# The last stage with fp16 parts instead of 4-byte ones, pairs of tiles, and rows finished by ScalarE and GpSimd

## The edit

- All parts in the last stage's matmuls (weights high and low, rows high and low) are fp16 instead of 4-byte fp32r; weights are scaled by 16 and rows by 32 through the exponentials' biases. The dense path is now taken only if |s|, |t| are at most 4 (was 40) and each column of W has a squared sum of at most 4; otherwise the kernel walks the edges.
- The blocks go through 5 slots of two tiles each. ScalarE rounds and VectorE subtracts a pair in one instruction; tile 0 is alone. Weighing stays one instruction per tile.
- Table rows: ScalarE scales a row in place and then rounds it; the low part is a plain difference, by VectorE for the first three rows and by GpSimd for the others.
- Rows of finished groups but the last: ScalarE scales, sums, squares and normalises (four passes of a row), GpSimd adds the residual and makes the inverse deviation, VectorE keeps the reciprocal and one small instruction for the variances.
- In the first group the late pieces of the exponentials come every 4 tiles instead of every 2.

```diff
-SPAN = 40.0
+SPAN = 4.0
+W_NORM = 2.0
+WEIGHT_SCALE = 16.0
+ROW_SCALE = 32.0
...
+        scale = SPAN / W_NORM ** 2
+        nc.vector.scalar_tensor_tensor(out=self.squares[:], in0=self.w1[:, 0, 0:D], scalar=scale, in1=self.w1[:, 0, 0:D],
+                                       op0=ALU.mult, op1=ALU.mult).then_inc(self.squared, 1)
+        nc.vector.scalar_tensor_tensor(out=self.junk, in0=self.w1[:, 1, 0:D], scalar=scale, in1=self.w1[:, 1, 0:D],
+                                       op0=ALU.mult, op1=ALU.mult).then_inc(self.squared, 1)
+        dve.wait_ge(self.squared, 2)
+        nc.vector.tensor_tensor(self.squares[:], self.squares[:], self.junk, ALU.add).then_inc(self.squared, 1)
+        dve.wait_ge(self.squared, 3)
...
+            pe.wait_ge(weights.squared, 3)
+            nc.tensor.matmul(tp[0:1, 0, P:P + D], c["ones"][:], weights.squares[:], start=True, stop=True)
...
-            nc.vector.tensor_reduce(wide[:, 0:1], tp[0:1, 0, 0:P], AX.X, ALU.max).then_inc(st_ends, 1)
+            nc.vector.tensor_reduce(wide[:, 0:1], tp[0:1, 0, 0:P + D], AX.X, ALU.max).then_inc(st_ends, 1)
...
-    slots = 4
+    slots = 5
+    units = [(0,)] + [(t, t + 1) for t in range(1, TILES, 2)]
+    UNITS = len(units)
+    assert TILES % 2 == 1 and UNITS % slots == 0
...
-        high, low = sb("d_rows_high", [P, TILES, HT], F32R), sb("d_rows_low", [P, TILES, HT], F32R)
+        high = sb("d_rows_high", [P, TILES, HT], F16)
+        wgt = sb("d_weights", [P, slots, 2, cols])
+        low = sb("d_rows_low", [P, TILES, HT], F16)
...
-        wgt, wh, wl = sb("d_weights", [P, slots, cols]), sb("d_weights_high", [P, slots, cols], F32R), \
-            sb("d_weights_low", [P, slots, cols], F32R)
-
-        rd, rs = sb("d_rweights", [P, GROUP]), sb("d_rstd", [P, GROUP])
-        stats, mv, ve = sb("d_stats", [P, nc.vector.BN_STATS_DIM]), sb("d_mv", [P, GROUP, 2]), sb("d_var_eps", [P, GROUP])
+        wh, wl = (sb(f"d_weights_{s}", [P, slots, 2, cols], F16) for s in ("high", "low"))
...
-        KEEP = 1
-        FINISH = 4
-        APART = 4
-        THREES = 20
+        KEEP, INVERT, SCALE, SUM, SQUARE, VARIANCE, NORMAL, AT_ONCE = 2, 5, 6, 8, 10, 13, 15, 4
+        SPREAD_EVERY, SPREAD_LATER = 4, 4
...
+        def in_unit(t):
+
+            return (t + 1) // 2, (t + 1) % 2
+
+        def weights_of(which, t):
+            u, k = in_unit(t)
+            return which[:, u % slots, k]
+
+        def unit_of(which, u):
+            return which[:, u % slots] if len(units[u]) == 2 else which[:, u % slots, 1]
+
+        def free_unit(eng, sem, J, u, per_tile=False):
+
+            if u >= slots:
+                done = units[u - slots][-1] + 1 if per_tile else u - slots + 1
+                eng.wait_ge(sem, J * (TILES if per_tile else UNITS) + done)
+            elif not isinstance(J, int) or J >= 1:
+                back = u - slots + UNITS
+                done = units[back][-1] + 1 - TILES if per_tile else back + 1 - UNITS
+                eng.wait_ge(sem, J * (TILES if per_tile else UNITS) + done)
...
+            def variances(J):
+
+                dve.wait_ge(squared, J * GROUP + GROUP)
+                nc.vector.tensor_scalar(ve[:], squares[:], 1.0 / D, EPS, ALU.mult, ALU.add).then_inc(var_ready, GROUP)
...
-                    nc.vector.scalar_tensor_tensor(out=low[:, m, :], in0=staged[m // GROUP % 2][:, m % GROUP, :],
-                                                   scalar=t_scale[:, m:m + 1], in1=high[:, m, :], op0=ALU.mult,
-                                                   op1=ALU.subtract).then_inc(low_ready, 1)
+                    nc.vector.tensor_tensor(low[:, m, :], staged[m // GROUP % 2][:, m % GROUP, :], high[:, m, :],
+                                            ALU.subtract).then_inc(low_ready, 1)
...
-                def weights_low(J, t):
-                    dve.wait_ge(rounded, J * TILES + t + 1)
-
-                    free_block(dve, used, J, t)
-                    nc.vector.tensor_tensor(wl[:, slot(t), :], wgt[:, slot(t), :], wh[:, slot(t), :],
-                                            ALU.subtract).then_inc(split, 1)
+                def weights_low(J, u):
+                    dve.wait_ge(rounded, J * UNITS + u + 1)
+
+                    free_unit(dve, used, J, u, per_tile=True)
+                    nc.vector.tensor_tensor(unit_of(wl, u), unit_of(wgt, u), unit_of(wh, u), ALU.subtract).then_inc(split, 1)
 
                 def body(J, finish):
 
                     dve.wait_ge(s_ready, spreads if finish else FIRST)
-                    for t in range(TILES):
-                        if finish and t == FINISH:
+                    for u, tiles in enumerate(units):
+                        if finish and u == INVERT:
                             invert(J - 1)
-                        weigh(J, t)
-                        if not finish and t == 0:
-                            for m in range(ROWS_AHEAD - 1):
-                                rows_low(m)
-                            weights_low(J, 0)
-                        if t >= (1 if finish else 2):
-                            weights_low(J, t - 1)
-                        if not finish:
-                            if t + ROWS_AHEAD < TILES and (t + ROWS_AHEAD) % GROUP == 0:
-                                set_ones((t + ROWS_AHEAD) // GROUP)
-                            if t + ROWS_AHEAD - 1 < TILES:
-                                rows_low(t + ROWS_AHEAD - 1)
-
-                        r, late = divmod(t - FINISH - 2, APART)
-                        if finish and late == 0 and 0 <= r < GROUP:
-                            add_and_stats(J - 1, r)
-                        if finish and late == 2 and 0 <= r < GROUP:
-                            normalise(J - 1, r)
-                    weights_low(J, TILES - 1)
+                        for t in tiles:
+                            weigh(J, t)
+                            if not finish and t == 0:
+                                for m in range(ROWS_AHEAD - 1):
+                                    rows_low(m)
+                            if not finish:
+                                if t + ROWS_AHEAD < TILES and (t + ROWS_AHEAD) % GROUP == 0:
+                                    set_ones((t + ROWS_AHEAD) // GROUP)
+                            if not finish and t == 0:
+                                weights_low(J, 0)
+                        if u >= (1 if finish else 2):
+                            weights_low(J, u - 1)
+                        if finish and u == VARIANCE:
+                            variances(J - 1)
+                    weights_low(J, UNITS - 1)
...
-                                 scale=-(1.0 - ALPHA)).then_inc(s_ready, 1)
+                                 bias=c["scales"][:, 0:1], scale=-(1.0 - ALPHA)).then_inc(s_ready, 1)
...
-                    nc.scalar.activation(high[:, m, :], staged[m // GROUP % 2][:, m % GROUP, :], ACT.Copy,
-                                         scale=t_scale[:, m:m + 1]).then_inc(high_ready, 1)
+                    row = staged[m // GROUP % 2][:, m % GROUP, :]
+                    nc.scalar.activation(row, row, ACT.Copy, scale=t_scale[:, m:m + 1]).then_inc(rows_scaled, 1)
+                    act.wait_ge(rows_scaled, m + 1)
+                    nc.scalar.copy(high[:, m, :], row).then_inc(high_ready, 1)
...
-                def round_high(J, t):
-                    act.wait_ge(weighted, J * TILES + t + 1)
-
-                    free_block(act, used, J, t)
-                    nc.scalar.copy(wh[:, slot(t), :], wgt[:, slot(t), :]).then_inc(rounded, 1)
+                def round_high(J, u):
+                    act.wait_ge(weighted, J * TILES + units[u][-1] + 1)
+
+                    free_unit(act, used, J, u, per_tile=True)
+                    nc.scalar.copy(unit_of(wh, u), unit_of(wgt, u)).then_inc(rounded, 1)
+
+                def rows_of(J, u, at):
+                    return range(AT_ONCE * (u - at), min(GROUP, AT_ONCE * (u - at + 1))) if u >= at else range(0)
+
+                def scale(J, r):
+
+                    if r == 0:
+                        act.wait_ge(inverted, 2 * J + 2)
+                    act.wait_ge(kept, J * GROUP + r + 1)
+                    nc.scalar.activation(y[:, r, 0:D], y[:, r, 0:D], ACT.Copy, scale=rd[:, r:r + 1]).then_inc(divided, 1)
+
+                def add_up(J, r):
+                    act.wait_ge(added, J * GROUP + r + 1)
+                    if r >= 1:
+                        act.wait_ge(row_summed, J * (GROUP + 1) + r)
+                    nc.scalar.activation(junk[:], y[:, r, 0:D], ACT.Copy, accum_out=row_sums[:, r:r + 1]).then_inc(row_summed, 1)
+
+                def negate_means(J):
+                    act.wait_ge(row_summed, J * (GROUP + 1) + GROUP)
+                    nc.scalar.activation(shift[:], row_sums[:], ACT.Copy, scale=-1.0 / D).then_inc(row_summed, 1)
+                    act.wait_ge(row_summed, J * (GROUP + 1) + GROUP + 1)
+
+                def square(J, r):
+                    if r >= 1:
```

(100 more changed lines are left out.)

9 lines of the change are left out of this document (6 added, 3 removed).

## What the kernel has to compute

```python
h = x @ W                                   # 256 -> 256
s, t = h @ a[:256], h @ a[256:]
e = exp(-leaky_relu(s[src] + t[dst], 0.2))  # one weight per edge
h_prime = segment_sum(e * h[dst], src) / segment_sum(e, src)
x = layernorm(x + relu(h_prime))
```

## Where the time went without the edit

| | |
|---|---|
| time, median of 3 runs | 2382.27 us (2379.13 to 2384.0) |
| time of the profiled execution | 2379.74 us |
| its span in the profile | 2378.0 us |
| granted TensorE clock, mean | 0.989 |
| TensorE matmuls, busy | 2313.5 us (97%), 16,121 |
| VectorE busy | 1946.9 us (82%) |
| ScalarE busy | 1044.6 us (44%) |
| GpSimd busy | 615.2 us (26%) |
| last stage: first and last matmul start | 1492.6 and 2367.3 us |

### One profiled run, no edit

How to read it: one execution, slowest core, us unless ns; L and a number is a source line. 1 busy time by engine, 2 the same in 40 slices (tenths; PEclk the granted TensorE clock), 3 DMA queues, 4 the chain that set the end, 5 groups by cost and what they waited for, 6 DMA issues and landing times.

```text
span 2378.0 us, 47113 instructions
## 1 busy us (share of the span) xinstructions
PE 2313.5 (97%) x16121; PEld 1780.0 (75%) x16121; DVE 1946.9 (82%) x3254; ACT 1044.6 (44%) x1880; POOL 615.2 (26%) x679
## 2 busy tenths in 40 slices
PE   7999979999999999899999998999999999999997
PEld 5777645555555555466666665999999999999997
DVE  8999977777777777577777775899989898989897
ACT  2444445555555555344444544554343334333432
POOL 5999921111111111243444331000000010101010
PEclk9999989999999999999999999999999999999999
DMA  2111133333333333501241101564646555554543
GB/s 80 49 46 46 35 119 134 136 145 127 156 128 143 138 128 155 198 32 63 78 131 61 55 32 63 126 134 95 125 93 122 93 107 109 96 117 94 125 92 84
DMA packets 416739, 243.02 MB, mean 102 GB/s; under 512 B 333872, under 2 KB 408368, under 8 KB 410320
## 3 DMA queue, kind: packets, MB, share of 16 engines
q1 hardware_dynamic: 408336, 231.40, 35.3%
q10 hardware_dynamic: 7056, 6.43, 0.8%
q0 software_dynamic: 1200, 3.28, 0.5%
HBM read 48.25 MB, written 112.48 MB: 68 GB/s over the span
## 4 chain that ended last, share of the span: by engine, by line
PE 47%; issue 35%; POOL 2%; DMA 1%; DVE 1%; SPq 0%; POOLq 0%; ACT 0%; ACTq 0%
PE b_pagg L1556 22%; PE u_hf L681 11%; PE u_mo L665 7%; PE b_pcounts L1567 6%; POOL d_rstd L1939 2%; PE u_tp L654 2%; PE u_tp L725 0%; DMA u_agg<-agg 0%; DMA e_pair<-in_pairs,e_idx_now 0%; SPq L613 0%; DVE b_lo_hot L1142 0%; DMA agg<-b_sums 0%; SPq L172 0%; DVE b_key_hot L1142 0%; SPq L176 0%
## 5 line engine op out<-in xcount | busy, mean ns | idle before, releaser
L1965 PE MATMUL d_acc<-d_rows_high,d_weights_high 128*128 128x258 f32 x2401 | 678.7, 283 | 6.5 <-DVE d_weights_low L1821 4.4
L1966 PE MATMUL d_acc<-d_rows_low,d_weights_high 128*128 128x258 f32 x2401 | 677.4, 282 | 0.0
L1967 PE MATMUL d_acc<-d_rows_high,d_weights_low 128*128 128x258 f32 x2401 | 677.1, 282 | 0.0
L1556 PE MATMUL b_pagg<-x_parts,b_counts 128*128 128x512 f16 x2401 | 581.8, 379 | 0.0
L1910 ACT CAST d_weights_high<-d_weights 128x896 fp32r<-128x896 f32 x343 | 323.6, 945 | 481.1 <-DVE d_weights L1813 254.7
L1965 PEld LDWEIGHTS d_acc<-d_rows_high,d_weights_high 128*128 128x128 f32 x2401 | 454.0, 189 | 7.4 <-issue 5.6
L1966 PEld LDWEIGHTS d_acc<-d_rows_low,d_weights_high 128*128 128x128 f32 x2401 | 454.0, 189 | 0.0
L1967 PEld LDWEIGHTS d_acc<-d_rows_high,d_weights_low 128*128 128x128 f32 x2401 | 453.9, 189 | 0.0
L1595 ACT CAST b_counts<-b_pcounts 128x784 f16<-128x784 f32 x392 | 318.3, 812 | 296.4 <-PE b_pcounts L1567 293.3
L1821 DVE TENSOR_TENSOR d_weights_low<-d_weights,d_weights_high 128x896 fp32r<-128x896 f32 x343 | 373.0, 1087 | 44.1 <-ACT d_weights_high L1910 42.8
L1813 DVE SCALAR_TENSOR_TENSOR d_weights<-d_s_exp,d_t_cap,d_counts 128x896 f32<-128x896 f16 (+1 forms) x343 | 392.8, 1147 | 11.6 <-issue 9.2
(11 more groups left out here) (174 smaller groups left out, 2669.7 us busy)
## 6 DMA issues: line engine op xcount, KB each, us to landing
edge_counts<-b_counts SPq DMA_DIRECT2D x49, 1568.0 KB, 5.1
node_table<-u_table SPq DMA_DIRECT2D x7, 903.0 KB, 4.7
qx<-in_x SPq DMA_DIRECT2D x49, 128.0 KB, 2.0
x_table<-x_tile ACTq DMA_DIRECT2D x49, 128.0 KB, 1.7
agg<-b_sums SPq DMA_DIRECT2D x49, 128.0 KB, 4.2
u_x<-x_table SPq DMA_DIRECT2D x7, 896.0 KB, 5.2
u_agg<-agg SPq DMA_DIRECT2D x7, 896.0 KB, 7.3
u_nodes<-in_x SPq DMA_DIRECT2D x7, 896.0 KB, 5.1
```

The lines of the kernel that those rows point to most:

```text
L1556: last = nc.tensor.matmul(pagg[:, o, :], c16[:, o, hi, :], x1_parts[:, hi].rearrange("p m d -> p (m d)"), start=(hi == 0), stop=(hi == TIL ...
L1965: nc.tensor.matmul(acc[:, r, 0:HT], a, high[:, t, :], start=(t == 0), stop=False)
L1966: nc.tensor.matmul(acc[:, r, 0:HT], a, low[:, t, :], start=False, stop=False)
L1967: return nc.tensor.matmul(acc[:, r, 0:HT], b, high[:, t, :], start=False, stop=(t == TILES - 1))
```

## Timing with the edit

Run time went down by 2.7%.

The changed kernel takes 2318.11 us, median of 4 runs (2315.55 to 2318.76); the ratio to the kernel before is 0.9731, 95% interval 0.9715 to 0.9748. (One of the four runs of before in that comparison, at 2927.3 us, was disturbed and is left out of the ratio.)

The account below looks back on a forecast made before the run. TensorE's matmul spacing was taken to bound the last stage, with VectorE narrowly keeping up. The sum was 2382.3 - 71 + 8.6 = about 2320 us; the forecast was 2319 us, range 2301 to 2342.

Parts of the forecast that it names:

- The size of the step: Last stage's 258-column matmuls: fp16 operands bring 119.05 ns down to an estimated 109.2 ns, taking 71 us off the path.
- That VectorE keeps up, narrowly: Last stage: VectorE's work for a pair of tiles, at most 4.47 us, fits within TensorE's 4.59 us.
- The row finishing, which took its spare time, leaves it: Last stage: finishing rows moves off VectorE, helping it keep up; no separate time in the sum.
- The costs given back: Last stage: start, range test with squares of the weights, and group ends together return 8.6 us of the gain.
- the start: Start of the last stage: first pair's remainders wait for four weighings instead of two and a double remainder, about 3.6 us.
- the range test: The longer range test and the squares of the weights cost about 1 us.
- the group ends: Ends of the last stage's groups: thinner slack costs perhaps 4 us.
- The wait for the first pair: Start of the last stage: remainders wait for four weighings and a double remainder, about 3.6 us.
- The way to the other side: Last stage: 119 ns belongs to the 258-column shape, six group starts wait some 2 us each; about 2399 us; slower: 0.04.

## Afterwards

### Why the prediction was right, and what in it was off

The prediction was 2319 us (2301 to 2342) and the change measured 2318.11 us. It argued that TensorE's matmul spacing bounds the last stage, that fp16 operands shorten it, and that VectorE would just keep up.

**The main cause: fp16 operands stream faster than 4-byte ones.** The spacing of the 258-column matmuls went from 119.05 to 109.9 ns at a granted clock of 1.00 in both, and 7,203 x 9.15 ns = 65.9 us. With the parts made fp16 in the kernel before and nothing else, it took 2333.5 us, 46 us less than the 2379.2 us beside it, with VectorE then in the way at times. With 320 columns instead of 258, one execution each, the 4-byte kernel grew by 199.8 us and the changed one by 175.6 us; in the middle of the stage the spacing grew by 0.454 and 0.416 ns per added column. So the 4-byte price is one per column streamed, about 9%, and not a fixed one per matmul.

**The size of the step was taken a little too large.** The prediction took 109.2 ns per matmul, and so 71 us, from six fp16 matmuls of 512 columns in the counting stage: 215 ns each, 1.7 ns more than their columns at 2.4 GHz. That addend came from a difference of two times rounded to 10 ns. The trace shows 109.9 ns, an addend of 2.4 ns, and 65.9 us. The Trainium skill, page TensorE: Matmul & The Clock Gate, section Back-to-back issue gap, gives N/2.4 + 2.5 ns at full clock for an isolated matmul; that makes an estimate of 110.0 ns for 258 columns, and the trace agrees with 109.9. For a stream in which every matmul has its own weight load, as here, the same section gives much less at many columns, about 131 ns at 512; the counting stage's 512-column matmuls stand 215 ns apart, so there the measurement decides.

**That VectorE keeps up, narrowly, held, but only thanks to the pairs and the ring.** The changed kernel has 1,365 matmuls in 150 us, which is TensorE at its own pace. Without pairs, with the ring of 4 and 3 tiles, there were 1,325 and the kernel took 2333.5 us; with a ring of 7 tiles 2328.2 us; with pairs in a ring of 5 pairs, and VectorE still finishing the rows, 2317.65 us. So of the 16 us beyond the operands about 5 are the ring's depth in single tiles and some 10 come with the pairs. These 10 are net: the kernel with pairs starts its products 3.5 us later and needs 4.8 us more for the first group (129.1 against 124.2 us), and from the second group on it needs 683.2 us where the ring of 7 single tiles needed 699.2, 16 us less. How these divide between the fixed cost saved and a ring that holds 10 tiles instead of 7 was not tried apart. VectorE's 4.13 us per two tiles became 4.07; an estimate from that, 0.06 us x 24 pairs x 6 groups, is about 9 us.

**"The row finishing, which took its spare time, leaves it" was true and worth nothing.** Given back to VectorE, it left the time at 2317.65 us against 2318.11. VectorE was then busy for 142 to 148 of 150 us, and behind the start of the stage TensorE waited for it twice, 0.9 us in all. The prediction gave it no term in the sum, and rightly; it named it as a reason for which VectorE would keep up, and with pairs and the deeper ring it was not needed.

**The costs given back were 8.6 us in the prediction**: 3.6 for the start, 1 for the range test, 4 at the group ends. The first group is measured from the first product to ScalarE's first copy of a finished row, 993 matmuls later. Before: 1492.7 to 1621.3 us = 128.6 us, where 993 x 119.05 ns = 118.2 us. After: 1495.1 to 1620.4 us = 125.3 us, where 993 x 109.9 ns = 109.1 us. What exceeds the matmuls went from 10.4 to 16.2 us, so the start cost 5.8 us more. The wait for the first pair that was named is in it, 2.6 us. Not in the sum was that the clock, which in both kernels is at its lower level when the products begin, was granted 0.50 until 1507.9 us, where before it was back at 1.00 at 1495.5 us: about 48 matmuls instead of 13 stood 214 ns apart, some 3.8 us more. The range test and the squares cost nothing visible.

Behind the first group the changed kernel needs 2306.8 - 1620.4 = 686.4 us for 6,210 matmuls, 3.9 us more than 6,210 x 109.9 ns; the kernel before needed 746.0 us, 6.7 us more than at 119.05 ns. So the later groups gave nothing back; they lost 2.8 us less than before. One wait of the kernel before is gone: 2.3 us for low parts in the last group, before its last four tiles.

```profile
2357.28 0.36 PE L1965 MATMUL d_acc<-d_rows_high,d_weights_high 128*128 128x258 f32 x1 [2.30 <-DVE d_weights_low L1821]
```

At the group starts the changed kernel has a single gap, of 2.9 us (waits of the stretch 1640 to 2300 us):

```profile
PE d_acc L2062 <- issue: 2.9, 1, 2.9
```

It stands at 1850.7 us, before the first product of the fourth group, where TensorE's loop over pairs of groups goes round for the second time. The distance of the two matmuls there is 1.8 us in the kernel before, 3.2 us in the changed one and 2.0 to 3.2 us in the five others, so a gap at this place did not come with the change. In the kernel before, the profile has TensorE wait there for ScalarE's copies of finished rows; in the changed one it shows nothing that TensorE waited for, and the cause stays open.

The sum by these figures is 65.9 - 5.8 + 2.8 = 62.9 us, the shortening of the products' stretch. The prediction had 71 - 8.6 = 62.4 us. The gain was 5 us too large and the costs 5.6 us too large (5.8 at the start less the 2.8 of the later groups is 3.0), so the path and its main term were right, and that the forecast lies within 1 us of the time is luck.

**The way to the other side** (119 ns belongs to the shape, and the group starts stall) did not happen: the same shape ran at 109.9 ns as soon as the operands were fp16, and of six group starts one had a gap.

### What to carry to other kernels

When TensorE is the pace and its operands are 4-byte, look at the spacing of its matmuls against columns/2.4 GHz: here a part of 9% that grew with the columns went away with 2-byte parts, at equal clock. Before doing so, add up what the engine that feeds it needs per tile, since a gain of 8% on one engine meets a feeder that was at 93%: here pairing its instructions and deepening the ring mattered together, and moving other work off it did not. A wait at a stage's start can cost more than its own length: here the clock was at its lower level for 10 us more of products. That is one comparison and not a rule; in the changed kernel with 320 columns the first tile was followed by a wait too, 1.5 us, and the clock was at 1.00 from 1500 us on.

### What the hardware showed that was not expected

The weight loads halved in length with fp16, and this was not the gain. Their durations, of the kernel with 320 columns and 4-byte parts, and of the changed kernel:

```profile
L1969 PEld LDWEIGHTS d_acc<-d_rows_high,d_weights_high 128*128 128x128 f32 x2401 | 453.9, 189 | 8.0 <-issue 8.0
```

```profile
L2062 PEld LDWEIGHTS d_acc<-d_rows_high,d_weights_high 128*128 128x128 f16 x2401 | 235.3, 98 | 40.3 <-issue 10.1
```

The Trainium skill, page TensorE: Matmul & The Clock Gate, section Weight-path perf modes — Fast Weight Load (FWL) and DoubleRow, says that a fast weight load applies to full 128-column weights that are not FP32 and that it measured about 2x; 189 against 98 ns agrees, though no run here shows which mode a load was in. If the load were the floor, 320 columns would have hidden it at 135.7 ns; 4-byte matmuls stood at 147.2 ns.

GpSimd and VectorE get in each other's way. In the first group, where GpSimd makes the low parts of the rows, groups of instructions of the changed kernel between 1500 and 1620 us:

```profile
L1852 DVE SCALAR_TENSOR_TENSOR d_weights<-d_s_exp,d_t_cap,d_counts 128x896 f32<-128x896 f32 x45 | 62.1, 1418 | 0.0
L1860 DVE TENSOR_TENSOR d_weights_low<-d_weights,d_weights_high 128x1792 f16<-128x1792 f32 x25 | 56.2, 2251 | 0.0
...
L2025 POOL TENSOR_TENSOR d_rows_low<-d_y,d_rows_high 128x258 f16<-128x258 f32 x23 | 36.4, 1589 | 24.5 <-ACT d_rows_high L1927 24.2
```

Weighing takes 1418 ns, where the kernel before has 1146 in the same stretch. In the later groups two weighings beside GpSimd's row sums took 3.15 us, and 2.21 us in the kernel without those sums. GpSimd's sum of a row took 1.4 to 1.6 us where it started beside a weighing and 2.5 us where it started beside a double remainder; how long it takes with VectorE idle no run shows. The Trainium skill, page GPSIMD Engine Reference, section Specifications, has GpSimd and VectorE share their SBUF interfaces, with contention when a VectorE instruction has two SBUF inputs; weighing has two, and the trace agrees. Work handed to GpSimd is thus paid for in part by VectorE; after the start of the stage it cost no time here, as TensorE was still the pace.

The 4-byte spacing is not quite constant. In the kernel before, at a group's end, with ScalarE and DMA nearly idle and VectorE less and less busy, 33 matmuls took 1865.90 - 1862.06 = 3.84 us, 116.4 ns each, against 119.05 on the average, at the same granted clock of 1.00:

```profile
1862.06 0.28 PE L1965 MATMUL d_acc<-d_rows_high,d_weights_high 128*128 128x258 f32 x1
...
1865.90 0.28 PE L1965 MATMUL d_acc<-d_rows_high,d_weights_high 128*128 128x258 f32 x1
```

From 1866.3 us on it was about 120 ns again, the first 1.5 us of it with those engines still idle, so their load does not explain it. Why 4-byte operands stream about 9% slower, and why the amount moves, was not settled.
